# Mixture of experts: narrow and wide tiles in turn at the end, and the down-projection two tiles behind

**Trace summary.** One profiled execution on the slowest core, in us unless ns is written; L12 is line 12 of the kernel. 1 busy time (PEld: TensorE's weight loads), 2 busy tenths in 40 slices (PEclk: granted clock), 3 DMA queues, 4 the chain that ended last, 5 costly groups with the idle time before them and its releaser, 6 DMA issues.

```text
span 631.8 us, 15261 instructions
## 1 busy us (share of the span) xinstructions
PE 553.4 (88%) x4441; PEld 451.1 (71%) x4442; DVE 426.6 (68%) x833; ACT 304.2 (48%) x631; POOL 397.2 (63%) x493
## 2 busy tenths in 40 slices
PE   0668898988999896598898999999999999999882
PEld 0246685867777785587786888888888888887661
DVE  3788898989899998365855556555665566556331
ACT  3427557475757564173542444444444544443440
POOL 1312435766758686456885777877787777777542
PEclk9869989799989899688998999999999999999997
DMA  7200516162534253522565233433344333424221
GB/s 252 87 2 0 161 41 215 63 220 92 198 116 152 83 168 118 183 87 86 159 130 84 45 61 50 67 61 62 48 65 67 59 56 53 59 42 55 41 24 19
DMA packets 43052, 57.31 MB, mean 91 GB/s; under 512 B 4226, under 2 KB 37506, under 8 KB 43010
## 3 DMA queue, kind: packets, MB, share of 16 engines
q1 hardware_dynamic: 29716, 38.96, 20.3%
q0 software_dynamic: 13296, 17.83, 17.1%
HBM read 32.10 MB, written 24.68 MB: 90 GB/s over the span
## 4 chain that ended last, share of the span: by engine, by line
PE 59%; DVE 21%; issue 7%; POOL 5%; DMA 3%; ACT 3%; POOLq 0%; DVEq 0%; SPq 0%; ACTq 0%
PE ps L581 31%; PE ps L595 14%; DVE ff L872 5%; PE ps L405 4%; DVE st L827 3%; PE ps L568 2%; PE ps L591 2%; POOL wes L1217 2%; PE ps L483 2%; DVE xr L954 1%; DVE ff L840 1%; POOL dispatched_rows L1201 1%; DVE qt L867 1%; POOL pw L1190 1%; DVE wes L945 1%
## 5 line engine op out<-in xcount | busy, mean ns | idle before, releaser
L581 PE MATMUL ps<-xT,wes 128*128 128x256 f16 (+1 forms) x1872 | 203.1, 265 | 4.3 <-DVE xT L1109 2.3
L581 PEld LDWEIGHTS ps<-xT,wes 128*128 x1872 | 173.6, 98 | 29.1 <-issue 6.7
L1276 POOL DMA_INDIRECT out<-vv,toks x71 | 118.3, 1666 | 76.8 <-DVE vv L1131 55.4
L1201 POOL DMA_INDIRECT dispatched_rows<-rows,dest x64 | 75.8, 1184 | 18.8 <-issue 18.8
L768 ACT ACTIVATE xT<-ps 128x512 f16<-128x512 f32 (+1 forms) x39 | 21.7, 558 | 113.4 <-PE ps L568 110.6
L776 ACT ACTIVATE kk<-ps,b1s 128x256 f32<-128x256 f32 (+1 forms) x80 | 36.2, 453 | 48.1 <-PE ps L581 44.4
L1117 DVE TENSOR_SCALAR ff<-ff 128x1024 f32<-128x1024 f32 (+1 forms) x20 | 12.8, 642 | 68.6 <-ACT ff L778 68.6
L405 PE MATMUL ps<-xT,wp 128*128 128x512 f16 x192 | 49.1, 410 | 11.0 <-ACT kk L722 5.9
L1117 DVE TENSOR_SCALAR at<-at 128x1024 f32<-128x1024 f32 (+1 forms) x19 | 12.8, 674 | 62.8 <-ACT at L778 62.8
L595 PE MATMUL ps<-wes,ots 128*128 x432 | 54.9, 278 | 0.0
L776 ACT ACTIVATE qq<-ps,b1s 128x256 f32<-128x256 f32 (+1 forms) x76 | 34.8, 458 | 39.5 <-PE ps L581 38.4
(11 more groups left out here) (168 smaller groups left out, 1119.8 us busy)
## 6 DMA issues: line engine op xcount, KB each, us to landing
wst<-we SPq DMA_DIRECT2D x24, 512.0 KB, 3.8
qt<-dispatched_rows SPq DMA_DIRECT2D x32, 260.0 KB, 2.8
xs<-x SPq DMA_DIRECT2D x8, 512.0 KB, 4.7
xr<-x SPq DMA_DIRECT2D x8, 512.0 KB, 5.6
out<-xr SPq DMA_DIRECT2D x8, 512.0 KB, 3.9
dispatched_rows<-pads SPq DMA_DIRECT2D x9, 260.0 KB, 3.7
out<-vv,toks POOLq DMA_INDIRECT x71, 3.9
dispatched_rows<-rows,dest POOLq DMA_INDIRECT x64, 3.5
```

The lines of the kernel that those rows point to most:

```text
L581: mm = pe.matmul(bank(j)[:, g * RT:g * RT + i.rows], lhs, xTm(i)[:, 2 * c + k, :], start=n == 0, stop=n == len(terms) - 1)
L1201: pool.indirect_dma_start(rows_dram, bass.IndirectOffsetOnAxis(ap=dest[:, z.par, i, c_:c_ + 1], axis=0), rows_i[:, z.par, c_, :], None).th ...
L1276: pool.indirect_dma_start(out, bass.IndirectOffsetOnAxis(ap=toks[:, z.slot, s:s + 1], axis=0), y_of(z)[:, s], None, compute_op=ALU.add).th ...
```

**Starting point.**

| | before |
|---|---|
| median of 3 runs | 634.12 us (633.97 to 635.25) |
| the profiled execution, its own time | 633.61 us |
| its span | 631.8 us |
| TensorE matmul busy over the span | 553.4 us (88%) |
| VectorE | 426.6 us (68%) |
| GpSimd | 397.2 us (63%) |
| ScalarE | 304.2 us (48%) |
| TensorE busy from 500 to 520 us | 20.00 of 20 us |
| TensorE busy from 597 to 604 us | 6.06 of 7 us |
| TensorE busy from 618 to 632 us | 2.15 of 14 us |

**Reference program.**

```python
def _layernorm(x, axis=-1, eps=1e-05): ...
# x: (8, 512, 256) f32. First a gated-linear-attention layer is added to x:
x = x + _L0_attn_ref(_layernorm(x, axis=-1), Wq, Wk, Wv, Wo, norm_w)
# then a mixture of 8 experts, 2 for each of the 4096 tokens:
xf = x.reshape(B * L, D)                       # D = 256
gate = xf @ gate_w
weights, sel = jax.lax.top_k(gate, k=2)
weights = jax.nn.softmax(weights, axis=-1)
h = jnp.einsum('ecd,td->tec', dense_1_w, xf) + dense_1_b[None]   # 2 * 512 columns
h = swiglu(h)           # g, v = even, odd columns; clip; g * sigmoid(1.702 g) * (v + 1)
y = jnp.einsum('edf,tef->ted', dense_2_w, h) + dense_2_b[None]
y_sel = jnp.take_along_axis(y, sel[:, :, None], axis=1)
out = jnp.einsum('tkd,tk->td', y_sel, weights)
```

**Change tried.** The order of the last twelve tiles (27 to 38) becomes narrow, wide, narrow, wide and so on, with the last two narrow: a tile at position c takes the table entry `ORDER[c]`, and its width follows. The number of tiles of each width stays. On all engines the down-projection, its results and its scatter belong to tile c - 2 in place of c - 1, and those of the last two tiles follow after the last up-projection. The loop over tiles now ends at 22, as the tiles of mixed width are unrolled. Buffers and their number stay.

```diff
--- before.py
+++ after.py
@@ -47,6 +47,11 @@
 SETUP, ROUTE_A, ROUTE_B, PLAN, WSTEPS = 16, 12, 5, 29, 6
 
 
+MIXED = 27
+ORDER = list(range(MIXED))
+for _n in range(NT - NW):
+    ORDER += [NW + _n] + ([MIXED + _n] if MIXED + _n < NW else [])
+
 CF = {}
 _at = 0
 for _name, _n in (("ident", P), ("mask", P), ("base", E), ("eidx", E), ("tile", NT), ("tile_row", NT),
@@ -81,14 +86,14 @@
         super().__init__(j, c, 4)
         self.slot = c % 4
         self.turn = j + c // 4
-        self.rows = RT if c < NW else P
+        self.entry = self.n if c < MIXED else ORDER[c]
+        self.rows = RT if c < MIXED or ORDER[c] < NW else P
         self.parts = self.rows // P
 
     def upto_parts(self, per, back=0):
         if not isinstance(self.n, int):
             return self.upto(2 * per, 2 * per * (1 - back))
-        n = self.n + 1 - back
-        return per * (2 * min(n, NW) + max(n - NW, 0))
+        return per * sum(SR if e < NW else 1 for e in ORDER[0:max(self.n + 1 - back, 0)])
 
 
 def build_kernel(nc, x, wqkv, wo, norm_w, gate_w, we, b1, b2, cf, ch, pad, out):
@@ -321,7 +326,7 @@
                 i = Tile(j, c)
                 wait_apart(sp, ("tx_done", i.upto(1, -3)),
                                ("w_ready", i.upto(WSTEPS, -3 * WSTEPS)))
-                row = sp.value_load(roff[0:1, bass.ds(i.n, 1)], min_val=0, max_val=SPARE)
+                row = sp.value_load(roff[0:1, bass.ds(i.entry, 1)], min_val=0, max_val=SPARE)
                 sp.dma_start(row_buffer(tile_words, i), rows_dram[bass.ds(row, i.rows), :].rearrange("(s p) n -> p s n", p=P)).then_inc(xg_in[i.slot], 16)
 
             def early_rows(tiles):
@@ -375,8 +380,8 @@
                 sp.wait_ge(disp[i], 16 * 2 * C * NSEQ // 2)
 
             tile_in(0, EARLY)
-            pipelined(sp, 7, 30, tile_in, 4)
-            for c in range(31, NT):
+            pipelined(sp, 7, 22, tile_in, 4)
+            for c in range(23, NT):
                 tile_in(0, c)
             sp.wait_ge(S["x2_out"], 16 * NSEQ)
             sp.wait_ge(S["zero_out"], 16)
@@ -596,15 +601,15 @@
                 mm.then_inc(S["g2_done"], 1)
 
             def expert(i):
-                return pe.value_load(etab[0:1, bass.ds(i.n, 1)], min_val=0, max_val=E - 1)
-
-            def tile(j, c, t=True, u=True):
-                i, z = Tile(j, c), Tile(j, c - 1)
+                return pe.value_load(etab[0:1, bass.ds(i.entry, 1)], min_val=0, max_val=E - 1)
+
+            def tile(j, c, t=True, d=True):
+                i, z = Tile(j, c), Tile(j, c - 2)
                 if t:
                     tile_transposed(Tile(j, c + 1))
-                if u:
-                    up(i, expert(i))
-                down(z, expert(z))
+                up(i, expert(i))
+                if d:
+                    down(z, expert(z))
 
             def bridge():
 
@@ -641,12 +646,12 @@
                 tile_transposed(early[EARLY])
 
             bridge()
-            tile(0, EARLY)
-            pipelined(pe, 7, 30, tile, 4)
-            for c in range(31, NT - 1):
-                tile(0, c)
-            tile(0, NT - 1, t=False)
-            tile(0, NT, t=False, u=False)
+            tile(0, EARLY, d=False)
+            pipelined(pe, 7, 22, tile, 4)
+            for c in range(23, NT):
+                tile(0, c, t=c + 1 < NT)
+            for c in range(NT - 2, NT):
+                down(Tile(0, c), expert(Tile(0, c)))
 
 
         @block.scalar
@@ -769,7 +774,7 @@
                     .then_inc(S["xh_ready"], 1)
 
             def gated(i):
-                e = act.value_load(etab[0:1, bass.ds(i.n, 1)], min_val=0, max_val=E - 1)
+                e = act.value_load(etab[0:1, bass.ds(i.entry, 1)], min_val=0, max_val=E - 1)
                 wait(act, "h_ready", i.upto(4, -4))
                 for q in range(FJ):
                     act.wait_ge(S["g1_done"], i.upto(FJ, q + 1))
@@ -814,8 +819,8 @@
 
             bridge()
             tile(0, EARLY)
-            pipelined(act, 7, 30, tile, 4)
-            for c in range(31, NT - 1):
+            pipelined(act, 7, 22, tile, 4)
+            for c in range(23, NT - 1):
                 tile(0, c)
             gated(Tile(0, NT - 1))
 
@@ -1131,11 +1136,12 @@
                     dve.tensor_scalar(y_of(z)[:, s], bank(6 + z.par)[:, s * D:(s + 1) * D], wrow[:, z.slot, 1, s:s + 1],
                                       1 / (SH * SW), ALU.mult, ALU.mult).then_inc(S["y_ready"], 1)
 
-            def tile(j, c, t=True):
+            def tile(j, c, t=True, d=True):
                 if t:
                     columns_low(Tile(j, c + 1))
                 hidden(Tile(j, c))
-                results(Tile(j, c - 1))
+                if d:
+                    results(Tile(j, c - 2))
 
             def bridge():
 
@@ -1170,12 +1176,12 @@
                 columns_low(early[EARLY])
 
             bridge()
-            tile(0, EARLY)
-            pipelined(dve, 7, 30, tile, 4)
-            for c in range(31, NT - 1):
-                tile(0, c)
-            tile(0, NT - 1, t=False)
-            results(Tile(0, NT - 1))
+            tile(0, EARLY, d=False)
+            pipelined(dve, 7, 22, tile, 4)
+            for c in range(23, NT):
+                tile(0, c, t=c + 1 < NT)
+            for c in range(NT - 2, NT):
+                results(Tile(0, c))
 
 
         @block.gpsimd
@@ -1256,7 +1262,7 @@
                 wait_apart(pool, (xg_in[i.slot], i.turn * 16 + 16),
                                  ("added", i.upto_parts(16, 4)))
                 m = row_buffer(tile_rows, i)[:, :, D:D + 4]
-                ef = pt[:, 2, bass.ds(i.n, 1)].broadcast_to((P, i.parts))
+                ef = pt[:, 2, bass.ds(i.entry, 1)].broadcast_to((P, i.parts))
                 same, w = (wrow[:, i.slot, q, 0:i.parts] for q in range(2))
                 pool.tensor_copy(toks[:, i.slot, 0:i.parts], row_buffer(tile_words, i)[:, :, D]).then_inc(S["w_ready"], 1)
                 pool.tensor_tensor(same, m[:, :, 3], ef, ALU.subtract).then_inc(S["w_ready"], 1)
@@ -1276,9 +1282,10 @@
                     pool.indirect_dma_start(out, bass.IndirectOffsetOnAxis(ap=toks[:, z.slot, s:s + 1], axis=0),
                                             y_of(z)[:, s], None, compute_op=ALU.add).then_inc(S["added"], 16)
 
-            def tile(j, c):
+            def tile(j, c, d=True):
                 row_weights(Tile(j, c))
-                scatter(Tile(j, c - 1))
+                if d:
+                    scatter(Tile(j, c - 2))
 
             def bridge():
 
@@ -1310,11 +1317,12 @@
                 pool.wait_ge(S["x2_out"], 16 * NSEQ)
 
             bridge()
-            tile(0, EARLY)
-            pipelined(pool, 7, 30, tile, 4)
-            for c in range(31, NT):
+            tile(0, EARLY, d=False)
+            pipelined(pool, 7, 22, tile, 4)
+            for c in range(23, NT):
                 tile(0, c)
-            scatter(Tile(0, NT - 1))
+            for c in range(NT - 2, NT):
+                scatter(Tile(0, c))
 
 
 # ---- launch: one core ----
```

**Estimate beforehand.** TensorE bounds the expert tiles and the chain of scatters the end: TensorE's last matmul 4.9 us sooner, yet the span ends at 633.7 to 633.9, not 631.8 us, 2.1 us more; forecast 636.2 us, range 633.6 to 638.6.

**Effect.** Run time stayed within half a per cent, up by 0.41%.

| | before | after |
|---|---|---|
| median over the comparison | 632.99 us (20 runs, 630.84 to 635.89) | 635.46 us (20 runs, 633.84 to 639.28) |
| ratio to before, 95% interval | 1 | 1.0041 [1.0028, 1.0054] |
| span of the profiled execution | 631.8 us | 633.1 us |

A forecast was written before the change was run, and what follows sets the result against it.

The forecast's parts named there:

- The chain of scatters sets the end: Behind the last up-projection: each scatter waits until the one before has landed; three tiles' scatters follow, in place of two.
- Its length: From tile 36's down-projection (612.8 us): first scatter near 615.3, end of the span at 633.7 to 633.9 us.
- Narrow up-projections gain 3.4 us: TensorE, last tiles: six of seven stand behind wide down-projections, in place of two; 4 x 0.86 = 3.4 us gained.
- 0.6 us less of gaps ahead of up-projections: TensorE, short gaps ahead of narrow up-projections (the longest 0.34 us): about 0.6 us of them goes.
- The last down-projection's wait of 0.94 us goes: TensorE, at the end: the 0.94 us wait ahead of the last down-projection goes.
- Sum on TensorE of 4.9 us: TensorE's last matmul would end at about 616.2 us, not 621.1, a gain of 4.9 us.
- The loop gains nothing from distance two: Earlier in the loop: TensorE is busy throughout, with no wait that two tiles of distance would remove.
- The strongest other way, 632.2 us: Alternation also hides 0.65 us gaps ahead of narrow down-projections and other sequencer lag, another 4 us; faster had chance 0.12.

The follow-up runs named there:

- the kernel with three narrow tiles last: The changed kernel with the alternation begun one tile later, so that the last three tiles are narrow; 635.2 us, ratio to before 1.0034.

**Why the prediction was right on the time, and where its steps were off.**

The main cause of the outcome: with the down-projection two tiles behind (a distance of two, where the kernel before had one), the results of the last tiles come out later, and the scatters, which must land one after another, run on behind TensorE. Counted from the first tile of the new order, TensorE's last matmul came 2.9 us sooner, and what follows it grew from 10.7 to 16.6 us. With the two scatters of the last wide tile (tile 36) left out, and all of TensorE's work kept, the time fell by 0.86% (5.4 us) against the changed kernel. With the down-projection two tiles behind and the old order the kernel was 0.45% slower than before; with the new order and the down-projection one tile behind (the order alone) 0.86% faster; with both changes 0.41% slower.

The prediction said 636.2 us, 2.1 us above the 634.12 us it started from; measured were 635.46 us, and a ratio of 1.0041, 2.6 us above the 632.99 us of before in the same comparison.

That the difference was met to 0.5 us is in part luck. The prediction let TensorE's last matmul come 4.9 us sooner and had 17.6 us behind it; the profiled executions show 2.9 us and 16.6 us. The one error makes the forecast too fast, the other too slow, and they offset each other in part. Point by point:

- *The chain of scatters sets the end.* Right. The timeline of GpSimd in the changed kernel has its last three scatters. All three start behind TensorE's last matmul (616.47 us), with nothing beside them but one weighing of results on VectorE (0.48 us, at 620.68), and in brackets stands how long GpSimd was idle before each:

```profile
616.77 1.56 POOL L1282 DMA_INDIRECT out<-vv,toks  x1 [0.30 <-issue]
621.31 1.55 POOL L1282 DMA_INDIRECT out<-vv,toks  x1 [2.98 <-DVE vv L1136]
625.71 1.56 POOL L1282 DMA_INDIRECT out<-vv,toks  x1 [2.85 <-DMA out<-vv,toks]
```

- *Its length.* Right to 0.2 us in each term and 0.3 us in the sum. From the end of the last wide tile's down-projection the prediction had 2.5 us to the first scatter (conversion and two results on VectorE), 1.96 to the second, twice 4.59, and 7.27 to the end. Measured: 2.33, 1.95, 4.54, 4.40 and 7.39. It let that down-projection end 3.4 us ahead of TensorE's last matmul, and it was 4.0 us: with these 0.3 us that is the 1 us by which what follows TensorE was shorter.
- *Narrow up-projections gain 3.4 us.* The size was right: seven of them took 28.6 us in sum before and 25.3 after, and the clock was granted at 1.00 in both stretches. The count behind it went by too narrow a rule. It took as fast those with a wide down-projection right ahead; with the order alone, at distance one, one was nearly as fast (3.73 us) right behind a narrow down-projection, because a wide up-projection stood shortly before. Wide work of either kind does it. The prediction's reading, a queue of instructions that wide work fills, fits this, but no run looked into it.
- *0.6 us less of gaps ahead of up-projections.* Wrong: they grew by 0.3 us in sum. The gaps before were 0.24, 0.25 and 0.34 us ahead of narrow ones; after, 0.23, 0.32, 0.25 and 0.31, the first three now ahead of wide ones. At distance two a narrow up-projection is followed by a narrow down-projection, so the thin stretch is longer.
- *The last down-projection's wait of 0.94 us goes.* Mostly wrong. It went, but a wait of 0.67 us for the PSUM bank of the tile two before, which VectorE had yet to empty, came in its place.
- *Sum on TensorE of 4.9 us.* Mis-sized for these two reasons: by the rows the narrow up-projections give 3.2 us, the gaps take 0.3 and the last wait gives 0.3, so 3.2 us, and the stretch shows 2.9.
- *The loop gains nothing from distance two.* Right, and it loses nothing: from the up-projection of tile 6 to that of tile 27 all takes 186 us either way, in executions where the up-projection of tile 6 itself took 7.1 us. With distance two kept up to tile 27 and one from tile 28 on the kernel was at 0.9923 of before, as with the order alone (0.9914).
- *The strongest other way, 632.2 us, if the order also hid the gaps ahead of narrow down-projections.* It didn't come: the gaps ahead of narrow down-projections stayed at 0.64 to 0.74 us.

What the prediction didn't see is that the two parts of the change work against each other. The alternation pays 5.4 us at distance one, where each narrow up-projection has a wide down-projection for a partner and the last wide tile's down-projection stands ahead of the last up-projection. Distance two pairs narrow with narrow (2.3 us of TensorE) and delays the scatters (4.6 us). The Trainium skill, Perfetto Trace Analysis, section Optimization Strategy, says that where the most contended engine changes over time, interleaving those regimes may improve performance. That condition isn't quite the one here, as TensorE was the busiest in both stretches of the kernel before, with 20.00 of 20 us among wide tiles and 6.06 of 7 us among narrow ones. Mixing the two still paid with the down-projection one tile behind, at 627.26 us against 632.38 before.

Going back to distance one at the last tile only, so that tile 36's down-projection and scatters stand ahead of the last up-projection, did not repair it: 633.63 us, 0.22% above before. There the first scatter of tile 34, still late, was the first of seven that ran without slack for 30.1 us. The last place at which a scatter waited for results, not for a landing, was two tiles earlier than I had looked. Going back to distance one from tile 28 on did repair it: 628.86 us, 0.77% under before.

**What to carry to other kernels.**

When a serial chain of transfers closes a kernel, ask of each reordering when the results of the last few tiles come out, and follow the chain back to the last transfer that waited for its data; all from there on is the end. Interleave thin and thick tiles so that a thin stage of one tile stands beside a thick stage of another: the distance between the stages decides which meet. A deeper pipeline bought nothing in this loop, where the bounding engine was busy throughout, and was paid for at its end.

**What the runs showed of the hardware.**

An indirect add of 128 rows of 256 f32 to DRAM mostly allowed the next dependent one after 4.3 to 4.7 us at the ends of these kernels, with three at 5.0 to 6.2 us, of which 1.6 us is GpSimd's own issue; the two of one wide tile, which need not wait for each other, mostly start 1.95 us apart. The Trainium skill, DMA: Bandwidth & Descriptors, section on the anatomy of one DMA, fits a DMA from GpSimd as 2.0 us plus bytes over 436 GB/s, which for these 131 KB is an estimate of 2.3 us; the scatters of this case took 3.8 to 3.9 us from issue to landing in each kernel's median (3.5 to 5.4 in all), so here the measurement decides. In the kernel with three narrow tiles last a wide tile's second scatter held the next for 6.2 us (611.32 to 617.50), some 1.6 us longer than usual, which is a part of why that kernel kept its long end.

The up-projection of tile 6, behind a wait of 2.35 us, took 7.1 us in five of the profiled executions and 5.4 in three, with the same code and about the same wait. The mean granted clock over 325 to 345 us was 0.91 of 2.4 GHz in the five, so a part of that stretch was at the lower level of 1.2 GHz, and 1.00 in the three. Kernels with the down-projection one and two tiles behind are in both groups, so that 1.7 us is the clock's and not the change's. It is as much as some effects here, and the reason to cut the traces at position 27:

```profile
334.87 7.15 PE L586 MATMUL ps<-xT,wes 128*128 128x256 f16 x48 [2.35 <-DVE xT L1114]
```

```profile
337.60 5.41 PE L586 MATMUL ps<-xT,wes 128*128 128x256 f16 x48 [2.35 <-DVE xT L1114]
```

The first row is of the changed kernel, the second of that with the order alone, both from the timeline of TensorE.
